# Expert slots of a mixture of experts: where the transpose of the next slot's input stands in TensorE's order

## The edit

In every slot but the last, the transpose of the next slot's x moves from behind the gate product's third matmul to ahead of it, right behind the four transposes. Nothing else differs.

```diff
-                        product(ps_g[p], p, gate_w, expert[j],
-                                None if first else lambda: back(t - 1, 1 - p)).then_inc(gate_done, 1)
-                        if not final:
-                            to_columns(turn, j + 1)
+                        def transposes():
+                            if not first:
+                                back(t - 1, 1 - p)
+                            if not final:
+                                to_columns(turn, j + 1)
+
+                        product(ps_g[p], p, gate_w, expert[j], transposes).then_inc(gate_done, 1)
                         product(ps_u[p], p, up_w, expert[j]).then_inc(up_done, 1)
                         if not first:
                             down(t - 1, 1 - p, expert[j - 1])
```

## The computation

```python
def _L0_ffn_ref(x, router_w, router_b, gate_w, up_w, down_w):
    logits = einsum('bth,eh->bte', x, router_w) + router_b      # x: (8, 256, 128), 8 experts
    topv, topi = top_k(logits, 2)
    gates = softmax(topv)
    # for every expert e, summed:
    w = sum(gates * (topi == e), axis=-1)
    h = silu(einsum('bth,fh->btf', x, gw)) * einsum('bth,fh->btf', x, uw)     # f = 512
    y = einsum('btf,hf->bth', h, dw)
    out = out + y * w[..., None]
```

## The kernel as it stood

| | |
|---|---|
| time, median of 3 (lowest to highest) | 844.27 us (843.21 to 844.87) |
| profiled execution: its time, its span | 843.55 us, 841.8 us |
| TensorE busy, all of the span | 694.1 us (82%) |
| VectorE, ScalarE, GpSimd busy | 508.1, 369.2, 341.1 us |
| TensorE busy in 280 to 290 us and in 710 to 720 us | 10.00 of 10.00 us, each |
| ScalarE busy in 280 to 290 us and in 710 to 720 us | 3.42 and 3.38 of 10.00 us |
| first and last transpose of a slot's x, layer by layer one group of 80 | 272.9 us, 816.4 us |

### Its profile

The page is one execution under the profiler, slowest core; times in us unless marked ns, Lnnn a source line. Parts: engine busy times, 40 slices in busy tenths (PEclk is TensorE's granted clock), DMA queues, the critical chain, the costliest instruction groups (busy, mean ns, idle before and its releaser), DMA issues. The chain is left out here.

```text
span 841.8 us, 16858 instructions
## 1 busy us (share of the span) xinstructions
PE 694.1 (82%) x5072; PEld 563.9 (67%) x5073; DVE 508.1 (60%) x1383; ACT 369.2 (44%) x841; POOL 341.1 (41%) x492
## 2 busy tenths in 40 slices
PE   1888888898774999998089999999998526999991
PEld 1666666665474888887078887888785425888880
DVE  3757777778267455554675767676671383555554
ACT  5266666676541333332325545555454212333332
POOL 1545455446123666663002222222223025666640
PEclk9779999999955899999578999999999657999996
DMA  8500000000020111121300000000000201111115
GB/s 306 202 0 2 2 0 0 0 0 1 1 60 6 42 46 44 44 44 29 100 1 2 4 2 2 0 1 1 1 0 3 59 1 35 45 45 44 44 35 157
DMA packets 24192, 29.59 MB, mean 35 GB/s; under 512 B 4177, under 2 KB 20178, under 8 KB 23634
## 3 DMA queue, kind: packets, MB, share of 16 engines
q1 hardware_dynamic: 19026, 18.51, 6.8%
q0 software_dynamic: 5120, 10.50, 4.9%
HBM read 20.47 MB, written 8.39 MB: 34 GB/s over the span
## 5 line engine op out<-in xcount | busy, mean ns | idle before, releaser
L375 POOL TENSOR_SCALAR_AFFINE_SELECT cw_probs<-cw_probs 128x256 f32<-128x256 f32 x128 | 52.2, 410 | 154.5 <-ACT cw_probs L417 154.0
L1305 POOL DMA_INDIRECT y_dram<-m_ys,m_dst_row x80 | 78.8, 985 | 69.3 <-DVE m_ys L1255 69.3
L1216 ACT COPY m_hid_t<-m_ps 128x256 f32<-128x256 f32 x80 | 29.8, 373 | 155.9 <-PE m_ps L1175 155.9
L853 POOL DMA_INDIRECT m_xs<-xn_dram,m_src_row x80 | 77.5, 969 | 45.5 <-issue 20.7
L520 DVE TENSOR_REDUCE a_row_max<-a_ps_s 128x2 f32<-128x512 f32 x128 | 85.0, 685 | 16.4 <-PE a_ps_s L627 14.8
L1183 PEld LDWEIGHTS m_ps<-down_w,m_hid_t 128*128 128x128 f32 x640 | 82.8, 191 | 11.0 <-issue 4.8
L1183 PE MATMUL m_ps<-down_w,m_hid_t 128*128 x640 | 85.2, 276 | 1.3 <-DVE m_hid_t L1247 1.3
L417 ACT ACTIVATE cw_probs<-c_ps_st 128x512 f32<-128x512 f32 (+1 forms) x128 | 62.7, 493 | 52.3 <-PE c_ps_st L578 49.2
L357 POOL TENSOR_TENSOR a_k_st<-a_k_all,consts 96x256 fp32r<-96x256 f32 x128 | 73.8, 612 | 29.1 <-DVE a_k_all L508 29.1
L421 ACT ACTIVATE a_probs<-a_ps_st 128x512 f32<-128x512 f32 x128 | 73.2, 597 | 18.6 <-PE a_ps_st L661 17.1
L1247 DVE COPY m_hid_t<-m_ps 128x256 f32<-128x256 f32 x80 | 34.0, 425 | 56.9 <-PE m_ps L1175 56.9
(11 more groups left out here) (235 smaller groups left out, 1847.5 us busy)
## 6 DMA issues: line engine op xcount, KB each, us to landing
m_y<-y_dram SPq DMA_DIRECT2D x16, 256.0 KB, 4.9
gate_lo<-in_gate_w SPq DMA_DIRECT2D x1, 2048.0 KB, 10.0
up_lo<-in_up_w SPq DMA_DIRECT2D x1, 2048.0 KB, 15.0
down_w<-in_down_w SPq DMA_DIRECT2D x1, 2048.0 KB, 19.5
xn_dram<-m_xn SPq DMA_DIRECT2D x8, 256.0 KB, 2.4
m_xs<-xn_dram,m_src_row POOLq DMA_INDIRECT x80, 2.6
y_dram<-m_ys,m_dst_row POOLq DMA_INDIRECT x80, 2.3
cw_probs<-in_c_wqT SPq DMA_DIRECT2D x1, 1024.0 KB
```

Source lines behind the costliest of these rows:

```text
L375: pool.affine_select(out=diag, in_=diag, compare_op=ALU.is_ge, fill=0.0, base=0, pattern=[[0, 2], [1, P]], channel_multiplier=-1).then_inc ...
L853: pool.indirect_dma_start(out=xs[t % RING][:, :], out_offset=None, in_=xn_dram[:, :], in_offset=bass.IndirectOffsetOnAxis(ap=src_row[:, t: ...
L1305: pool.indirect_dma_start(out=y_dram[:, :], out_offset=bass.IndirectOffsetOnAxis(ap=dst_row[:, t - 2:t - 1], axis=0), in_=ys[(t - 2) % RIN ...
```

## Timing with the edit

The kernel needs nearly the same time, 0.46% more.

The changed kernel takes 847.65 us (median of 13 executions, 844.22 to 849.35) against 844.12 us for the kernel before (13 executions beside them): a ratio of 1.0046, 95% interval 1.0034 to 1.0057. It is slower by 3.5 us by the medians and 3.9 us by the ratio; 844.3 us was forecast.

What follows compares the result with a forecast made beforehand. The prediction took TensorE's own instruction sequence, without idle time in mid-stage, to bound the kernel. The moved transpose summed to 0.11 - 0.11 = 0 per slot and slack held the delay: 844.3 us, no change, range 842.6 to 847.4.

Steps and rivals of the forecast that it cites:

- the sum for TensorE is 0: TensorE's own sequence, each slot: the transpose costs 0.11 us in either place, so 0.11 - 0.11 = 0 for all 80 slots.
- the first step: Mid-stage: TensorE has no idle time, a slot takes 2.89 us, and only changes to its own sequence or new waits count.
- the chain from the gate product: Gate product ends 0.11 us later; Silu, high part, low part, up product and next four transposes follow; Silu slips at most 0.11.
- 0.19 us of slack: At the four transposes' weight load: near 0.07 + 0.12 us, less the signal's latency; should just hold the 0.11 delay.
- The way to the other side: Signal needs most of the slack, four transposes wait: about 0.05 us per slot, 4 us, 848.3 us; chance of slower 0.22.

## Review

### Why the prediction of no change was wrong

The main cause: moving the transpose into the gate product ends that product 0.11 us later, and a chain hangs on its end: Silu and then the high part of the next x on ScalarE, its low part on VectorE, and TensorE's wait for the low part ahead of the next slot's first gate matmul. That matmul's piece of the chain of waits grew from 0.28 to 0.36 us, and an ordinary slot (one that holds this wait) from 2.89 to 2.95. With that matmul made to wait for the high part only, which is all that it reads, the changed kernel took 839.4 us and the kernel before 839.1, beside 843.3 for the kernel before as it stands: the loss of 3.5 us was gone, and about another 4 us with it.

- **Right: the sum for TensorE is 0.** A transpose was put at 0.11 us in either place, and it took 0.11 in both; a matmul behind it took 0.23 to 0.24 in both. With that matmul made to wait for the high part only, both orders have slots of 2.83 us.
- **Wrong, the first step: that TensorE has no idle time in mid-stage.** The prediction read this from a chain that runs over TensorE alone, and the busy share of 10.00 us in 10.00 seemed to say the same. But the gate matmul behind the down matmuls had 0.28 us in that chain where its neighbours had 0.23 to 0.24: some 0.05 us of every ordinary slot was a wait. A chain puts a short wait into the piece of the instruction that waited, and the busy share can't show it, as matmul records overlap (in the changed kernel the eight records of the four down matmuls fill 1.05 us, and the next matmul starts 0.92 after the first of them began). The Trainium skill says in Perfetto Trace Analysis, § Identifying the Most-Contended Engine, that TensorE's share of matmul busy time is not a good measure of how close a kernel is to its roofline, because pipelined instructions look smaller in the trace. The trace agrees on the measure: busy 10.00 of 10.00, and about 4 us to be had of the whole kernel. On the reason it differs: the records of the gate matmuls are 0.39 to 0.49 us long, where one takes 0.23 in the chain, so they look longer here.
- **Right in its links, wrong at its end: the chain from the gate product.** The prediction followed it to the four transposes, which need the product into `hid` (Silu's result times the up product), and found 0.19 us of slack, less the signal's latency, against a delay of 0.11. That slack exists: in the changed kernel with the wait for the low part moved, their weight load started 0.11 us later than the matmul ahead of it, and they still took 0.44. The step that made the forecast fail is that the chain was followed to one of its two consumers only, so that a wait which took 3.9 us was put at nothing. The low part also has a reader, or rather a waiter, on TensorE, and that one comes earlier: the next slot's first gate matmul, whose weight load begins 0.33 us behind the end of the low part, both in the kernel before (737.36 to 737.69) and after (739.78 to 740.11). There no slack was left before the change: that matmul already waited some 0.05 us.
- **The size.** The delay that reached TensorE was 0.07 us and not 0.11: before, Silu started 0.27 us after ScalarE's copy began (736.01 to 736.28), held by that copy, and now it starts 0.34 after (738.37 to 738.71), held by the gate product, which ends at 738.44 + 0.23 = 738.67. So a few hundredths were slack on ScalarE, and the first gate matmul grew by 0.07 to 0.08, an ordinary slot by 0.06. Over both stages that made 3.9 us (1.8 and 2.1). That is less than 0.06 for each of 80 slots, as not every slot waits there. The load follows the low part by 0.32 to 0.37 us in 61 slots before and 63 after, and 62 x 0.06 = 3.7; in nearly all others it comes later, up to 1.17 us behind the low part. In the second stage's chain, one slot in eight has 0.2 to 0.6 us of issue time ahead of its first gate matmul in either kernel, which covers the wait. That x is transposed one matmul earlier gave nothing in return: ScalarE takes it up only behind Silu (Silu from 738.71, the high part from 739.21).
- **The way to the other side** was that the four transposes wait for the product into `hid`, 0.05 us a slot and 848.3 us in all. The figure is close to what came, by luck, as its mechanism was not the one: the four transposes do not wait. With TensorE's wait for the low part moved behind the first two gate matmuls, the product into `hid` ended as late as before that, 1.18 us behind the start of the down matmuls, and yet the slot fell to 2.83 us. With the high part put ahead of Silu on ScalarE instead, and TensorE's wait left where it was, the low part came 0.77 us ahead of the load and the kernel took 840.4 us (ratio 0.9967), which shows the same chain from its other end.
- **A second sign that TensorE waits.** With one more transpose per slot in the changed kernel, ahead of the down matmuls, the slot stayed at 2.95 us: 80 transposes of 0.11 us, 8.8 us of work, cost 0.7 us by the medians and 1.9 by the ratios.

### What to carry to other kernels

An instruction that is moved into a product counts in two places: on its own engine, where its time can cancel, and in everything that hangs on that product's end. Follow each link of that chain to all who wait for it, not to the last link alone. Compare equal instructions in the chain of waits: one matmul that has 0.28 where its like has 0.23 can hold a wait, as it did here, even on an engine that looks busy throughout. And ask of each wait whether the next instruction reads what it waits for: here two matmuls stood behind a wait for data that only the third reads, and moving it behind them gave 0.5%.

### What the runs showed of the hardware that was not expected

Two waits of TensorE for VectorE were followed at very different distances by the load that they held back. From the end of the product into `hid` to the weight load of the transposes that waited for it there were 0.05 us (738.17 to 738.22, in the changed kernel with the wait for the low part moved). From the end of the low part to the load of the gate product there were 0.33 us in an ordinary slot, in both orders. Between these two stand register instructions of TensorE's sequencer; by the kernel's code they most likely work out where the expert's weights lie. One slot of the kernel after, the gate line's instructions from 739.75 to 740.2 us (count: duration in ns, min/median/max, first and last start in us):

```profile
L1166 PEldq ALU_OP  x2: 36/36/36, 739.8 to 739.9; - x2
L1166 PEldq FUSED_REGOPS  x1: 46/46/46, 740.0 to 740.0; - x1
L1166 PEld LDWEIGHTS m_ps<-gate_hi,m_xs_hi x1: 186/186/186, 740.1 to 740.1; 128*128 128x128 f32 x1
```

The low part ended at 739.78, and the first of them starts at 739.8 (the view rounds to 0.1): they run one after the other once the wait is over, and only then comes the load. Their own time is 36 + 36 + 46 = 118 ns; the rest of the 0.33 us lies around them. The first slot of each stage has two of them ahead of the load and not three (36 and 51 ns), and there the load came 0.23 to 0.24 us behind the low part, in both kernels. TensorE's granted clock was 0.50 in those slots, its level of 1.2 GHz, and 1.00, 2.4 GHz, in the ordinary slot shown, so the two are not alike in all else. That the wait would cost 0.05 us without them, or with them ahead of it, is argued from the other wait and was not tried.
